# Scores for the maxima in four 64x64 tiles of two heads, value products in two halves of 256 queries

### What is the reference?

```python
x = X                                            # (8, 512, 128), float32
x = layernorm(x + mamba2(x) + x)
def msa(x):                                      # 16 heads of 8 columns
    attn = softmax(einsum('bhnd,bhmd->bhnm', q, k) / sqrt(8))
    return einsum('bhnm,bhmd->bhnd', attn, v).reshape(b, n, d) @ w_proj
h = x + msa(layernorm(x) * ln1_w + ln1_b)
h = h + moe(layernorm(h) * ln2_w + ln2_b)        # argmax of 8 experts, hidden 512
out = layernorm(x + h)
```

### What does the change do?

The rows of the parts are stored in another order, so that the first 64 of the 72 rows hold all products but the smallest ones, and the scores for the maxima use those 64 rows alone. The two odd heads of each group are loaded once more, into partitions 64 to 127 of `q_odd` and `k_odd`. A score call computes 128 queries of two heads as four matmuls on four 64x64 tiles of the array, in place of two matmuls of 72x128 for 256 queries of one head. The value products are made in two calls of 256 queries each, after the second and the fourth transposed score of a step, in place of one call after the second.

```diff
@@ -20,6 +20,8 @@
 NP = 3
 KS = NP * NP * DK
 KR = 2 * NP - 1
+Q_PART = (0, 2, 1, 0, 2)
+KH = 64
 HG = 4
 KM = KS + HG * NP
 NG = AH // HG
@@ -264,9 +266,9 @@
                 def store_part(n, part, done):
                     sp.wait_ge(done, 2 * b + 1)
                     sp.sem_inc(passed_sp, 1)
-                    sp.dma_start(q_d[n], part[:, 0]).then_inc(qk_out, 16)
-                    if n + NP < KR:
-                        sp.dma_start(q_d[n + NP], part[:, 0]).then_inc(qk_out, 16)
+                    for a in range(KR):
+                        if Q_PART[a] == n:
+                            sp.dma_start(q_d[a], part[:, 0]).then_inc(qk_out, 16)
                     sp.wait_ge(done, 2 * b + 2)
                     sp.sem_inc(passed_sp, 1)
                     sp.dma_start(k_d[n], part[:, 1]).then_inc(qk_out, 16)
@@ -696,6 +698,8 @@
         zero16 = sb("zero16", [P, J * HG])
         q_st = sb("q_st", [P, 2, AH, T], BF16)
         k_st = sb("k_st", [P, 2, AH, T], BF16)
+        q_odd = sb("q_odd", [P, NG, HG // 2, T], BF16)
+        k_odd = sb("k_odd", [P, NG, HG // 2, T], BF16)
         own_head = sb("own_head", [HG * NP, HG])
         own_row = sb("own_row", [HG * NP, HG, T], BF16)
         v_tok = sb("v_tok2", [P, 2, T])
@@ -758,6 +762,7 @@
         xn2_done = sem("xn2_done")
         log_mm = sem("log_mm")
         log_done = sem("log_done")
+        passed_pe = keep["passed"]["pe"]
         passed_dve = keep["passed"]["dve"]
         passed_pool = keep["passed"]["pool"]
         passed_sp = keep["passed"]["sp"]
@@ -792,6 +797,8 @@
         def _(sp):
             q_d = d["q"].rearrange("b a (c i) t -> b (a c) (i t)", i=AH)
             k_d = d["k"].rearrange("b a (c i) t -> b (a c) (i t)", i=AH)
+            q_i = d["q"].rearrange("b a (c i) t -> b (a c) i t", i=AH)
+            k_i = d["k"].rearrange("b a (c i) t -> b (a c) i t", i=AH)
             R = NP * DK
 
             def load(b, p, g):
@@ -802,6 +809,14 @@
                                  q_d[bass.ds(b, 1), DK * n:DK * n + R, cols].rearrange("o r c -> (o r) c")).then_inc(qk_in[g], 16)
                     sp.dma_start(k_st[R * n:R * n + R, p].rearrange("p i t -> p (i t)")[:, cols],
                                  k_d[bass.ds(b, 1), :, cols].rearrange("o r c -> (o r) c")).then_inc(qk_in[g], 16)
+                for n in range(NP):
+                    rows_n = min(R, KH - R * n)
+                    odd = slice(KH + R * n, KH + R * n + rows_n)
+                    heads = slice(HG * g + 1, HG * g + HG, 2)
+                    sp.dma_start(q_odd[odd, g], q_i[bass.ds(b, 1), DK * n:DK * n + rows_n, heads].rearrange("o r i t -> (o r) i t")
+                                 ).then_inc(qk_in[g], 16)
+                    sp.dma_start(k_odd[odd, g], k_i[bass.ds(b, 1), 0:rows_n, heads].rearrange("o r i t -> (o r) i t")
+                                 ).then_inc(qk_in[g], 16)
 
             def load_v(b, p):
                 sp.dma_start(v_tok[:, p], d["v"][bass.ds(b, 1)].rearrange("o p n -> (o p) n")
@@ -863,16 +878,26 @@
 
         @block.tensor
         def _(pe):
-            def scores(b, g, i, u, p, r):
-
-                n = 2 * HG * NG * b + 2 * HG * g + 2 * i + u
-                if i == 0 and u == 0:
-                    pe.wait_ge(qk_in[g], 16 * 2 * NP * (b + 1))
+            def scores(b, g, m, u, p, r):
+
+                n = 2 * HG * NG * b + 2 * HG * g + 2 * m + u
+                if m == 0 and u == 0:
+                    pe.wait_ge(qk_in[g], 16 * 4 * NP * (b + 1))
                 if not (isinstance(n, int) and n < 2):
                     pe.wait_ge(s_max, n - 1)
-                for j in (2 * u, 2 * u + 1):
-                    mm = pe.matmul(s_ps[u][:, j % 2], q_st[0:KS, p, HG * g + i, j * P:(j + 1) * P],
-                                   k_st[0:KS, p, HG * g + i], start=True, stop=True)
+                    pe.sem_inc(passed_pe, 1)
+                j = 2 * (m % 2) + u
+                for a in range(2):
+                    for c in range(2):
+                        lo = j * P + KH * c
+                        if a == 0:
+                            of_q = q_st[0:KH, p, HG * g + 2 * (m // 2), lo:lo + KH]
+                            of_k = k_st[0:KH, p, HG * g + 2 * (m // 2)]
+                        else:
+                            of_q = q_odd[KH:2 * KH, g, m // 2, lo:lo + KH]
+                            of_k = k_odd[KH:2 * KH, g, m // 2]
+                        mm = pe.matmul(s_ps[u][KH * c:KH * c + KH, a], of_q, of_k, start=True, stop=True,
+                                       tile_position=(KH * a, KH * c))
                 mm.then_inc(s_mm, 1)
 
             def scores_t(b, g, m, i, p):
@@ -883,17 +908,22 @@
                 pe.matmul(t_ps[i % 2][:], k_st[0:KM, p, HG * g + i, m * P:(m + 1) * P], q_st[0:KM, p, HG * g + i],
                           start=True, stop=True).then_inc(st_mm, 1)
 
-            def values(b, g, m, p, r):
+            def values(b, g, m, half, p, r):
+
                 n = NG * b + g
-                pe.wait_ge(exp_done, HG * J * n + HG * (m + 1))
-                if m == 0:
+                if half == 0:
+                    pe.wait_ge(exp_done, HG * J * n + HG * (m + 1))
+                if half == 0 and m == 0:
                     pe.wait_ge(ot_done, n)
                     if g == 0:
                         pe.wait_ge(v_spread, b + 1)
+                cols = slice(half * T // 2, (half + 1) * T // 2)
                 for i in range(HG):
-                    mm = pe.matmul(pv_ps[32 * i:32 * i + 32, :], v_st[:, p, m, HG * g + i], p_t[:, (HG * m + i) % NPT],
-                                   start=(m == 0), stop=(m == J - 1), tile_position=(0, 32 * i))
-                mm.then_inc(pv_mm, 1)
+                    mm = pe.matmul(pv_ps[32 * i:32 * i + 32, cols], v_st[:, p, m, HG * g + i], p_t[:, (HG * m + i) % NPT, cols],
+                                   start=(m == 0 and half == 0), stop=(m == J - 1), tile_position=(0, 32 * i),
+                                   skip_group_check=True)
+                if half == 1:
+                    mm.then_inc(pv_mm, 1)
 
             def max_rows(b, g):
                 n = NG * b + g
@@ -954,10 +984,10 @@
                             scores_t(b, g, m, i, p)
                             if to and i % 2 == 0:
                                 scores(*to, m, i // 2, *((p, r) if g < 2 else (1 - p, r + p)))
-                            if i == 1 and m:
-                                values(b, g, m - 1, p, r)
-                            elif i == 1 and not (first and g == 0):
-                                values(*before(b, g), J - 1, p if g else 1 - p, r)
+                            if i % 2 and m:
+                                values(b, g, m - 1, i // 2, p, r)
+                            elif i % 2 and not (first and g == 0):
+                                values(*before(b, g), J - 1, i // 2, p if g else 1 - p, r)
 
                         if m == 0 and not (last and g == NG - 1):
                             if first:
@@ -982,7 +1012,8 @@
                             project(b - 1)
 
             batches(pe, body)
-            values(B - 1, NG - 1, J - 1, 1, B // 2 - 1)
+            for half in range(2):
+                values(B - 1, NG - 1, J - 1, half, 1, B // 2 - 1)
             pe.wait_ge(y_done, NG * B - 1)
             out_rows(B - 1, NG - 1)
             y_rows(B - 1)
@@ -1049,13 +1080,14 @@
             v.wait_ge(own_in, 16)
             v.tensor_copy(own_row[:], own_head[:].unsqueeze(2).broadcast_to([HG * NP, HG, T])).then_inc(set_dve, 1)
 
-            def maxima(b, g, i):
+            def maxima(b, g, m):
                 for u in range(2):
-                    n = 2 * HG * NG * b + 2 * HG * g + 2 * i + u
+                    n = 2 * HG * NG * b + 2 * HG * g + 2 * m + u
                     v.wait_ge(s_mm, n + 1)
-                    if i == 0 and u == 0 and not (isinstance(n, int) and n < 4 * HG):
+                    if m == 0 and u == 0 and not (isinstance(n, int) and n < 4 * HG):
                         v.wait_ge(mx_parts, 4 * (NG * b + g - 1))
-                    v.tensor_reduce(neg_max[:, g % 2, 2 * u:2 * u + 2, i], s_ps[u][:], AX_X, ALU.max, negate=True
+                    heads = slice(2 * (m // 2), 2 * (m // 2) + 2)
+                    v.tensor_reduce(neg_max[:, g % 2, 2 * (m % 2) + u, heads], s_ps[u][:], AX_X, ALU.max, negate=True
                                     ).then_inc(s_max, 1)
 
             def normalise(b, g):
@@ -1547,7 +1579,7 @@
             "x1_all": sb("x1_all", [P, NT, D]),
             "ident": sb("ident4", [P, T]),
             "ident_bf": sb("ident_bf", [P, P], BF16),
-            "passed": {e: sem(f"passed_{e}") for e in ("sp", "dve", "pool")},
+            "passed": {e: sem(f"passed_{e}") for e in ("sp", "pe", "dve", "pool")},
         }
         mamba_phase(nc, sem, d, keep)
         keep |= {
```

### What did one profiled run look like?

How to read it: one execution, slowest core, us unless ns; L and a number is a source line. 1 busy time by engine, 2 the same in 40 slices (tenths; PEclk the granted TensorE clock), 3 DMA queues, 4 the chain that set the end, 5 groups by cost and what they waited for, 6 DMA issues and landing times. The chain is left out here.

```text
span 930.3 us, 16226 instructions
## 1 busy us (share of the span) xinstructions
PE 802.6 (86%) x4589; PEld 403.6 (43%) x4590; DVE 593.3 (64%) x1161; ACT 458.7 (49%) x835; POOL 222.7 (24%) x322
## 2 busy tenths in 40 slices
PE   5989999999955599999999999999999952688881
PEld 5455565556633023333333333333333322677771
DVE  2353856676553677887877878787878328444442
ACT  2212224331313057877777777777777830333330
POOL 0112322232221100020111101020111011488873
PEclk9987999997957579999999999999999985799996
DMA  4520044323512652212221323123220100555540
GB/s 164 164 87 16 30 148 147 112 81 101 147 39 77 158 142 68 56 47 71 68 78 32 85 55 81 39 63 78 62 64 21 28 20 3 156 170 163 155 126 23
DMA packets 53296, 79.65 MB, mean 86 GB/s; under 512 B 9888, under 2 KB 32928, under 8 KB 52224
## 3 DMA queue, kind: packets, MB, share of 16 engines
q1 hardware_dynamic: 50048, 71.23, 27.5%
q0 software_dynamic: 3200, 7.87, 3.1%
HBM read 57.58 MB, written 17.43 MB: 81 GB/s over the span
## 5 line engine op out<-in xcount | busy, mean ns | idle before, releaser
L1058 DVE TENSOR_REDUCE neg_max<-s_ps 128x2 f32<-128x1024 f32 x256 | 308.4, 1223 | 78.6 <-PE s_ps L874 76.3
L1003 ACT ACTIVATE p_t<-t_ps 128x512 f32<-128x512 f32 x512 | 293.9, 595 | 94.5 <-PE t_ps L883 78.0
L883 PE MATMUL t_ps<-q_st,k_st 84*128 84x512 bf16 x512 | 196.7, 387 | 7.5 <-ACT p_t L1003 5.2
L874 PE MATMUL s_ps<-k_st,q_st 72*128 72x512 bf16 x512 | 160.6, 397 | 14.5 <-DMA k_st<-scratch_k 12.2
L894 PE MATMUL pv_ps<-p_t,v_st 128*32 128x512 f32 x1024 | 137.3, 608 | 1.3 <-ACT p_t L1003 1.0
L883 PEld LDWEIGHTS t_ps<-q_st,k_st 84*128 84x128 bf16 x512 | 49.4, 98 | 176.6 <-ACT p_t L1003 141.9
L1152 POOL TENSOR_TENSOR max_part<-neg_max,zero 128x16 bf16<-128x16 f32 x32 | 7.3, 229 | 357.5 <-DVE neg_max L1058 357.5
L305 PE MATMUL bank_a<-xt,w_tap 128*128 (+2 forms) x192 | 91.3, 636 | 0.0
L874 PEld LDWEIGHTS s_ps<-k_st,q_st 72*128 72x128 bf16 x512 | 48.4, 100 | 57.4 <-DVE neg_max L1058 16.0
L305 PEld LDWEIGHTS bank_a<-xt,w_tap 128*128 128x128 f32 x192 | 38.9, 207 | 46.4 <-issue 46.3
L1379 ACT ACTIVATE x_t<-xt_ps,ln_b,ln_w 128x128 f32<-128x128 f32 x40 | 18.3, 457 | 75.2 <-PE xt_ps L1349 75.2
(11 more groups left out here) (183 smaller groups left out, 978.2 us busy)
## 6 DMA issues: line engine op xcount, KB each, us to landing
w_k<-in_w SPq DMA_DIRECT2D x40, 256.0 KB, 2.7
q_st<-scratch_q SPq DMA_DIRECT2D x96, 96.0 KB
k_st<-scratch_k SPq DMA_DIRECT2D x96, 96.0 KB
decay_bc<-scratch_decay SPq DMA_DIRECT2D x8, 1024.0 KB, 5.6
scratch_q<-part SPq DMA_DIRECT2D x40, 128.0 KB, 1.7
cum_bc<-scratch_cum SPq DMA_DIRECT2D x16, 256.0 KB, 6.8
scratch_k<-part SPq DMA_DIRECT2D x24, 128.0 KB, 1.7
xt<-in_xt SPq DMA_DIRECT2D x8, 256.0 KB, 5.6
```

The lines of the kernel that those rows point to most:

```text
L874: mm = pe.matmul(s_ps[u][:, j % 2], q_st[0:KS, p, HG * g + i, j * P:(j + 1) * P], k_st[0:KS, p, HG * g + i], start=True, stop=True)
L883: pe.matmul(t_ps[i % 2][:], k_st[0:KM, p, HG * g + i, m * P:(m + 1) * P], q_st[0:KM, p, HG * g + i], start=True, stop=True).then_inc(st_mm, 1)
L1003: act.activation(p_t[:, (HG * m + i) % NPT], t_ps[i % 2][:], ACT.Exp, scale=SCALE).then_inc(exp_done, 1)
L1058: v.tensor_reduce(neg_max[:, g % 2, 2 * u:2 * u + 2, i], s_ps[u][:], AX_X, ALU.max, negate=True).then_inc(s_max, 1)
```

### How fast was the old version?

| | before |
|---|---|
| time, median of 3 runs | 937.4 us |
| profiled execution, own time | 932.6 us |
| its span | 930.3 us |
| TensorE busy | 802.6 us (86%) |
| VectorE busy | 593.3 us (64%) |
| ScalarE busy | 458.7 us (49%) |
| GpSimd busy | 222.7 us (24%) |
| maxima on VectorE (line 1058) | 308.4 us, 256 of 1223 ns |
| exponentials on ScalarE (line 1003) | 293.9 us, 512 of 595 ns |
| transposed scores (line 883) | 196.7 us, 512 of 387 ns |
| scores for the maxima (line 874) | 160.6 us, 512 of 397 ns |
| value products (line 894) | 137.3 us, 1024 of 608 ns |

### What was expected?

The prediction took a step to be mostly the sum of TensorE's starts. From 937.4 us it added 9 net on TensorE, 3 for output copies and 1 for loads, less 2 on ScalarE: 948 us, range 926 to 965.

### What happened to the run time?

New time over old: 1.0403, so slower.

The kernel takes 975.96 us after the change (median of 4 runs, 975.18 to 976.81), against 938.25 us before (936.12 to 940.22) in the same comparison: the ratio is 1.0403, with a 95% interval of 1.0384 to 1.0423. It is 38 us slower; 948 us had been predicted.

What follows compares the result with a forecast made beforehand.

Steps and rivals of the forecast that it cites:

- The value products in halves: Value products in each of 128 steps: streaming unchanged, one more visit to the packed layout at 0.17 us, 22 us more.
- nearly all of it: Attention on TensorE: of the net 9 us more, nearly all was claimed to lie on the path.
- The score calls: 256 score calls on TensorE: 0.39 us each with the visit's price instead of 0.44, saving 13 us.
- The start: Start of the attention: the 24 extra small loads of a batch run under the compute except here, about 1 us.
- the turns of the loop: Turns of the loop over the batches: the prediction has no term for them.
- The copy of the output after the second half: Output copy in 32 groups: waits for the second half while ScalarE has two other copies, about 0.1 us each, 3 us.
- the shorter blocks on ScalarE: Value products: two short blocks hold up ScalarE less than one of 1.00 us, 2 us saved.
- The strongest way out: Score calls: cheap layout entry, full overlap, 0.27 us a call, 44 us off less 22, near 916 us; faster had 0.25.

### Why was the prediction wrong?

The direction was right (slower, given 0.65), the size was not: 948 us was predicted with 926 to 965 as the range, and 976 us was measured. The largest single cause of the loss is that each half of the value products now stands between full-array matmuls and pays for getting into and out of the packed layout by itself. A batch of four groups at full clock takes 55.41 us instead of 52.53. With the value products split and nothing else changed it takes 55.09; with the same halves back to back it takes 52.60. Over the attention the slower batches make 19.8 us of the 43.3 us between the two profiled spans (930.3 and 973.6 us), and some 17.6 of these are the halves' by their share of the batch (2.56 of 2.88 us). The rest is a later start of the attention, 10.0 us, and the turns of TensorE's loop over the batches, 13.2 us.

**The value products in halves were predicted to cost 22 us on TensorE, at 0.17 us for one more visit to the packed layout in 128 steps.** The mechanism was right and the term was mis-sized. A half holds the array for 0.57 us, and the full matmul ahead of it takes 0.31 to 0.32 us until the next start instead of 0.22: 2 x 0.67 = 1.34 us for 1.08, so 0.26 us per step, 33 us in 128. Some 18 of them reached the time. That "nearly all of it" would lie on the path was a second error of this term: the starts of a step without side work added up to 2.84 us before, but it took 3.05, as a transposed score waited some 0.20 us for an exponential of ScalarE; after the change the step takes 3.11 us, and 0.20 of the 0.26 us went into that wait. So the 22 us come near the measured loss by luck, as a visit priced too low and a wait left out cancel each other. The Trainium skill, "TensorEngine Tiling (Array Packing)", section "Key Properties", says that a change of the tiling mode drains TensorE; the trace agrees, with 0.10 us on the way in and at least 0.07 us more on the way out (a half apart holds the array for 0.57 us, a half of the 1.00 us that both take together is 0.50). Taken from the step as a whole, the added visit costs 0.26 us, where the prediction had 0.17.

**The score calls were predicted to save 13 us.** This step failed. Four tiles of 64x64 do stream together, within 0.35 us from the first start to the next matmul, where two full matmuls took 0.44. But the 0.10 us on the way in takes that back: 0.45 us a call against 0.44. With the new loads and score tiles, but the value products in one piece, a batch takes 52.76 us, 0.23 us more than before. So the term has the wrong sign, and in steady state it is the larger error of the two: the 13 us that were to come off never did. The Trainium skill, "TensorEngine Tiling (Array Packing)", section "Theoretical Speedup", gives up to 2x for a small dimension of 64 or less; here, in calls as short as one matmul of 512 columns between matmuls of the full array, nothing of it is left.

**The start was given 1 us, and the turns of the loop nothing.** This is the largest miss: 10.0 and 13.2 us in the profiled execution. With the extra loads alone the kernel takes 1.0079 of the time before, about 7 us, and its batch at full clock is unchanged at 52.52 us. From the first load of the attention to the first transposed score it takes 31.31 us there and 31.49 in the whole change, 24.72 before: the loads delay the start by 6.6 to 6.8 us, as the first scores wait for them and the first row of maxima is transferred behind them. Another 4.5 us came from the granted clock, which rose 21 us after the first transposed score instead of 9; in another execution of the same kernel it rose after 10 us, so that part is not fixed. At the two turns of its loop TensorE stood still for 2.71 and 2.84 us, with nothing to wait for, and its granted clock fell to 0.50 behind that; before, it had stood 1.31 and 1.35 us and the clock had stayed at 1.00. With TensorE's loop written out as straight code, the four groups at and behind the turns took together 4.3 us more than the same groups of other batches, instead of 16.0 (2.8 before), but the median over its runs (975.37 us) gained nothing that can be told from the whole change; their mean granted clock was 0.911 in the execution of 957.94 us and 0.888 to 0.901 in the others. So the stall at the jump is shown, and a gain from removing it is not.

**The copy of the output after the second half was given 3 us, the shorter blocks on ScalarE 2 us back.** Neither can be told apart in the measured intervals; in the profile after, between 350 and 760 us, ScalarE waits for the value products ahead of that copy twice, 1.0 us in all.

**The strongest way out, 916 us with a call of 0.27 us, did not come.** The tiles overlap fully, as it assumed, and a call nevertheless costs 0.45 us with its way in.

What stays open is why the jump back at a turn costs TensorE 2.7 us in the changed kernel. It is neither the tiles nor the halves apart: with the loop kept, TensorE stood still for 2.39 to 2.97 us with nothing to wait for at both turns of every kernel in which it executes more instructions, also where the two halves were only put back to back (2.64 and 2.61 us there). The kernel before and the one with the loads alone have 4589 matmul records, and no such stall (at each turn TensorE waited for ScalarE, 1.31 to 1.58 us); those with it have 5101 to 6125. The transfers of program code go the same way. On the queue whose count rises only where TensorE's program was changed (q8), the page of the kernel before and of the one after have

```profile
q8 instruction: 19, 0.31, 0.2%
q8 instruction: 48, 0.79, 0.3%
```

(packets, MB, share of 16 engines), and the loads alone have 19. Between 490 and 700 us, which takes in both turns, it moved none before, 1 packet with the loads alone, and 16 to 20 in each kernel with more instructions on TensorE. This points to code that is fetched again when the loop jumps. It is argued and not shown, as no run varied the length of the loop alone.

### What carries over to other kernels?

Price packed tiles by the visit, not by the matmul: count how often the order of work goes from full-array to packed matmuls and back, and measure a visit from the starts on both sides of a packed group. Here it cost 0.26 us for the second half and 0.23 us for a score call (0.45 us less the 0.22 of its streaming). Splitting packed work is free in steady state as long as the parts stay next to each other (1.00 us for both halves together, 1.14 us plus two ways in when they are apart), and packing a call of two 512-column matmuls (0.44 us) between full ones returned nothing here. Look beside the steady state too: turns of a loop and the start of a phase are where TensorE stands still, and there a few microseconds of idleness cost several more at half the clock. More instructions in a long loop can cost there even when the matmuls themselves cost nothing: with the halves back to back the four groups at the turns took 11.5 us more than steady ones, and 2.8 before.

### What the hardware did that was not expected

- With the value products split and nothing else changed, the granted clock stayed at 0.50 for about 110 us of the attention, although TensorE's records left no idle time (85.00 us busy of 85.00 from 345 to 430 us). The kernel before had risen to 1.00 at 339 us. A group took 24.0 us there instead of 12.7, and this kernel took 979 to 1013 us, more than the whole change. Why the clock stayed low is open.
- Short idle times at a turn were followed by a drop of the clock: 2.71 us in the changed kernel, 1.58 us with the loads alone, 1.35 us with TensorE's loop written out (0.50 for some 3 us). Those of 1.31 and 1.35 us in the kernel before were not.
- Eight packed float32 matmuls of 256 columns (16 records) took the 1.00 us of four of 512: in steady state the number of matmuls and of weight loads did not count.
